# Masked graph attention on one core: who copies the PSUM sums out, in which column order, and when the rows are finished

### What does this kernel compute?

```python
h = jnp.maximum(_layernorm(x), 0.0)
h = (h @ W).reshape(n, heads, head_dim)
src = jnp.einsum('nhd,d->nh', h, a[:head_dim, 0])
dst = jnp.einsum('nhd,d->nh', h, a[head_dim:, 0])
e = src[:, :, None] + dst.T[None, :, :]
e = jnp.where(e > 0, e, 0.2 * e)
e = jnp.where(adj[:, None, :] > 0, e, -9e15)
out = jnp.einsum('nhm,mhd->nhd', softmax(e), h).reshape(n, heads * head_dim)
out = (out - mean(out)) / sqrt(var(out) + 1e-5) * gamma + beta
return x + out
```

### What does the change do?

ScalarE copies the sums of the even tiles out of PSUM and VectorE those of the odd ones, unscaled; the scaling by the coefficients and the additions are done later from SBUF, for four tiles in one operation. The 16 groups of columns are ordered by half, U or V, and head (before: by head, then half and U or V), in the weights and in PSUM. VectorE's copies stand one step later (k = 1), ScalarE's after its signs of step 3, and the ten stages of finishing take every second step from k = 5. The rows are finished in place in `x_res`, which has its own buffer, and the stores move with them.

```diff
-        weights_all = sb("weights", [P, NT, H, WC], fp16)
+        weights_all = sb("weights", [P, NT, 4, H * HA], fp16)
...
+        acc_u = [bank[i][:, 0:3 * H * HA].rearrange("p (m c) -> p m c", c=H * HA) for i in range(IB)]
...
-                    if ub == 12 and b > 0:
+                    if ub == 19 and b > 0:
                         store(b - 1, 0)
-                    if ub == 18 and b > 0:
+                    if ub == 28 and b > 0:
                         store(b - 1, 1)
-                    if ub == 22:
+                    if ub == 30:
 
                         sp.wait_ge(hsum_copied, 1)
                         if b > 0:
-                            sp.wait_ge(y_made_half, b * 2)
+                            sp.wait_ge(y_stored, 2 * 16 * b)
                         sp.dma_start(x_res, xr_v[b]).then_inc(x_res_loaded, 16)
...
-                def add_parts(b, it):
-
-                    dve.wait_ge(acc_copied, b * IB + it + 1)
-                    parts = scaled_sums[:, it % 2].rearrange("p (h z k) c -> p h z (k c)", z=2, k=2)
-                    nc.vector.tensor_tensor(sums[:, it].rearrange("p h k c -> p h (k c)"), parts[:, :, 0], parts[:, :, 1],
-                                            ALU.add).then_inc(parts_added, 1)
-
                 def copy_sums(b):
 
-                    if b > 0:
-                        dve.wait_ge(y_stored, 2 * 16 * b)
-                    for it in range(IB):
+                    for it in range(1, IB, 2):
                         if it < IB - 1:
                             dve.wait_ge(tile_done, b * (IB - 1) + it + 1)
                         else:
                             dve.wait_ge(masks_used, (b + 1) * NT)
-                        if b * IB + it >= 2:
-                            dve.wait_ge(parts_added, b * IB + it - 1)
-                        nc.vector.tensor_tensor(scaled_sums[:, it % 2, 0:FULL], acc[it], over(coefs[:, b * IB + it, 0:FULL], HA), ALU.mult).then_inc(acc_copied, 1)
-                        if it > 0:
-                            add_parts(b, it - 1)
-                    add_parts(b, IB - 1)
+                        nc.vector.tensor_copy(sums[:, it], acc_f[it]).then_inc(odd_copied, 1)
...
                     if stage == 0:
                         dve.wait_ge(y_made_half, b * 2 + q)
-                        dve.wait_ge(parts_added, b * IB + (q + 1) * HB)
-                        last = nc.vector.tensor_tensor(uu, sums[:, its, :, 0], sums[:, its, :, 1], ALU.add)
+                        dve.wait_ge(even_copied, b * HB + (q + 1) * HB // 2)
+                        dve.wait_ge(odd_copied, b * HB + (q + 1) * HB // 2)
+                        LOW = (2 * H - 1) * HA
+                        last = nc.vector.tensor_tensor(hi[:, :, 0:LOW], hi[:, :, 0:LOW], sums[:, its, 2 * H * HA:2 * H * HA + LOW], ALU.add)
                     if stage == 1:
...
+                        hi_m = hi.rearrange("p i (m c) -> p i m c", c=HA)
+                        last = nc.vector.tensor_tensor(hi_m, hi_m, over(coefs[:, b * IB + q * HB:b * IB + (q + 1) * HB], HA), ALU.mult)
                     if stage == 2:
...
+                        last = nc.vector.tensor_tensor(uu, uu, hi[:, :, H * HA:2 * H * HA], ALU.add)
...
                     if b > 0:
-                        if k == 0:
+                        if k == 1:
                             copy_sums(b - 1)
-                        if k == 1:
+                        if k == 4:
                             add_beta(b - 1)
-                        if 2 <= k < 10:
-                            finish_rows(b - 1, 0, k - 2)
-                        if 11 <= k < 19:
-                            finish_rows(b - 1, 1, k - 11)
+                        if 5 <= k < 45 and k % 2 == 1:
+                            finish_rows(b - 1, (k - 5) // 20, (k - 5) % 20 // 2)
...
+                def copy_sums(b):
+
+                    if b > 0:
+                        act.wait_ge(y_made_half, 2 * b)
+                    for it in range(0, IB, 2):
+                        act.wait_ge(tile_done, b * (IB - 1) + it + 1)
+                        nc.scalar.activation(sums[:, it], acc_f[it], ACT.Copy).then_inc(even_copied, 1)
+
                 act.wait_ge(steep_made, 1)
                 for t in range(STEPS):
                     signs(t)
+                    if t >= NT and t % NT == FLUSH_K:
+                        copy_sums(t // NT - 1)
+                copy_sums(BLOCKS - 1)
...
                             if b > 0:
-                                pe.wait_ge(acc_copied, (b - 1) * IB + it + 1)
+                                pe.wait_ge(odd_copied if it % 2 else even_copied, (b - 1) * HB + it // 2 + 1)
...
-                        nc.tensor.matmul(acc[it][:, ::2], edge_cols[:, group % 2, j, cols], w[:, 0:4 * H:2], start=False, stop=False,
+                        nc.tensor.matmul(acc_u[it][:, ::2], edge_cols[:, group % 2, j, cols], weights_all[:, k, ::2], start=False, stop=False,
                                          skip_group_check=True)
                         for h in range(H):
-                            parts = slice(4 * h, min(4 * h + 4, FULL))
                             mB = maskB[:, t % NMASK, h, cols]
-                            last = nc.tensor.matmul(acc[it][:, parts], mB, w[:, parts], start=False, stop=False, skip_group_check=True)
-                        last = nc.tensor.matmul(acc[it][:, FULL - 2], mB, w[:, FULL], start=False, stop=False, skip_group_check=True)
+                            nc.tensor.matmul(acc[it][:, h::H], mB, w[:, h:4 * H - 1:H], start=False, stop=False, skip_group_check=True)
+                        last = nc.tensor.matmul(acc[it][:, 2 * H - 1], mB, w[:, 4 * H - 1], start=False, stop=False, skip_group_check=True)
```

More of the change, by code:

```diff
@@ L79, in bass_gat_preln_kernel @@
     HI = 4
+    FLUSH_K = 3
     GIB = 4
@@ L89, in sem @@
             return ctx.enter_context(nc.semaphore(name))
-        weights_all = sb("weights", [P, NT, H, WC], fp16)
-        weights = weights_all[:, :, :, :].rearrange("p t h (k c) -> p t h k c", c=HA)
+        weights_all = sb("weights", [P, NT, 4, H * HA], fp16)
+        weights = weights_all[:, :, :, :].rearrange("p t m (h c) -> p t m h c", c=HA)
         ADJ = 2 * GJ * P
@@ L109, in bass_gat_preln_kernel @@
         negd = sb("negd", [P, NT, H], fp32)
-        coefs = sb("coefs", [P, NT, H * 4], fp32)
+        coefs = sb("coefs", [P, NT, H * 2], fp32)
         ident = sb("ident", [P, P], fp32)
@@ L159, in bass_gat_preln_kernel @@
         expV = ex[:, NT * H:2 * NT * H].rearrange("p (t h) -> p t h", h=H)
-        scaled_sums = sb("scaled_sums", [P, 2, H * 4, HA], fp32)
         def ln_buffers(region, at):
@@ L175, in ln_buffers @@
             }
+        x_res = sb("x_res", [P, IB, F], fp32)[:, :, :]
+        feat = sb("feat", [P, IB // 2, F], fp32)[:, :, :]
         s_second = hbig[:, 0:H * BI].rearrange("p (h i) -> p h i", i=BI)
@@ L187, in bass_gat_preln_kernel @@
         HB = IB // 2
[L188 to L193, removed]
+        sums = after(IB * (4 * H - 1) * HA).rearrange("p (i m) -> p i m", i=IB)
         row_st = after(6 * HB).rearrange("p (i c) -> p i c", c=6)
@@ L221, in bass_gat_preln_kernel @@
         pmisc = bank[5]
-        FULL = H * 4 - 1
-        acc = [bank[i][:, 0:FULL * HA].rearrange("p (m c) -> p m c", c=HA) for i in range(IB)]
+        GROUPS_ACC = 4 * H - 1
+        acc_f = [bank[i][:, 0:GROUPS_ACC * HA] for i in range(IB)]
+        acc = [acc_f[i].rearrange("p (m c) -> p m c", c=HA) for i in range(IB)]
+        acc_u = [bank[i][:, 0:3 * H * HA].rearrange("p (m c) -> p m c", c=H * HA) for i in range(IB)]
         cols16 = edge_cols[:, :, :, :].bitcast(u16)
@@ L282, in bass_gat_preln_kernel @@
         tile_done = sem("tile_done")
-        parts_added = sem("parts_added")
-        spare_clear = sem("spare_clear")
-        acc_copied = sem("acc_copied")
+        even_copied = sem("even_copied")
+        odd_copied = sem("odd_copied")
         rows_step = sem("rows_step")
@@ L393, in store @@
                 sp.wait_ge(y_made_half, b * 2 + q + 1)
-                sp.dma_start(out_v[b, q], yout[q]).then_inc(y_stored, 16)
+                sp.dma_start(out_v[b, q], x_res[:, q * HB:(q + 1) * HB]).then_inc(y_stored, 16)
             def fast_loads():
@@ L465, in _ @@
             nc.gpsimd.memset(tiny[:, :], 0.0).then_inc(consts_made, 1)
-            nc.gpsimd.memset(scaled_sums[:, :, FULL], 0.0).then_inc(spare_clear, 1)
             nc.gpsimd.memset(mean_rows[:, :, :], 0.0).then_inc(tiny_made, 1)
@@ L509, in _ @@
                     for q in range(2):
-                        pool.wait_ge(rows_step, b * 15 + 1 + q * 7 + 5)
+                        pool.wait_ge(rows_step, b * 19 + 1 + q * 9 + 7)
                         nc.gpsimd.tensor_tensor(row_var, row_mv[:, :, 1], epsc[:, 0:HB], ALU.add).then_inc(var_made, 1)
@@ L677, in _ @@
                             dve.wait_ge(hi_made, g * 2 + (k + 1))
```

(53 more changed lines are left out.)

### Where does the old version spend its time?

How to read it: one execution, slowest core, us unless ns; L and a number is a source line. 1 busy time by engine, 2 the same in 40 slices (tenths; PEclk the granted TensorE clock), 3 DMA queues, 4 the chain that set the end, 5 groups by cost and what they waited for, 6 DMA issues and landing times. The chain is left out here.

```text
span 1766.6 us, 55928 instructions
## 1 busy us (share of the span) xinstructions
PE 1601.0 (91%) x25159; PEld 1493.0 (85%) x25159; DVE 1620.9 (92%) x2228; ACT 1419.9 (80%) x1414; POOL 76.9 (4%) x82
## 2 busy tenths in 40 slices
PE   5708999999998999999998999999998999989994
PEld 5707899889997899889997899888997899979994
DVE  6578799999999999999999999999999999999896
ACT  6457789689896898789996799778996899879890
POOL 4000000010000000010000000000000100000000
PEclk9758999999999999999999999999999999999997
DMA  3328999799997999899996989879987989878940
GB/s 100 117 74 245 240 225 244 183 248 240 235 215 181 268 234 233 204 233 242 240 216 183 265 222 232 224 202 242 239 221 197 255 216 236 225 191 210 238 125 14
DMA packets 370864, 369.00 MB, mean 209 GB/s; under 512 B 275520, under 2 KB 300992, under 8 KB 370624
## 3 DMA queue, kind: packets, MB, share of 16 engines
q1 hardware_dynamic: 369584, 364.89, 81.4%
q10 hardware_dynamic: 1040, 0.52, 0.1%
HBM read 293.80 MB, written 4.46 MB: 169 GB/s over the span
## 5 line engine op out<-in xcount | busy, mean ns | idle before, releaser
L984 PE MATMUL psum<-weights,maskB 128*128 128x132 f16 (+1 forms) x16384 | 1513.8, 217 | 0.0
L984 PEld LDWEIGHTS psum<-weights,maskB 128*128 128x128 fp8e4 x16384 | 1265.6, 96 | 93.0
L979 PE MATMUL psum<-weights,edge_cols 128*128 128x264 f16 x4096 | 1145.5, 280 | 51.4 <-DVE maskB L732 50.5
L879 ACT ACTIVATE below<-s_first,steep 128x1024 fp8e4<-128x1024 f32 x640 | 679.6, 1137 | 127.2 <-DVE maskB L732 122.8
L879 ACT ACTIVATE below<-hbig,steep 128x1024 fp8e4<-128x1024 f32 x640 | 679.8, 1137 | 121.6 <-DVE maskB L732 117.0
L985 PE MATMUL psum<-weights,maskB 128*128 128x33 f16 x4096 | 743.7, 182 | 0.0
L732 DVE TENSOR_TENSOR maskB<-below,edge_cols 128x2048 uint16<-128x2048 uint16 x512 | 623.1, 1217 | 78.2 <-PE psum L985 31.7
L979 PEld LDWEIGHTS psum<-weights,edge_cols 128*128 128x128 fp8e4 x4096 | 403.6, 99 | 60.1 <-DVE maskB L732 59.3
L985 PEld LDWEIGHTS psum<-weights,maskB 128*128 128x128 fp8e4 x4096 | 402.6, 98 | 0.0
L709 DVE TENSOR_SCALAR region<-region 128x2048 uint8<-128x2048 f32 x256 | 312.9, 1223 | 10.8 <-DMA region<-in_adj_dram 10.7
L718 DVE TENSOR_SCALAR below<-s_first,negd 128x1024 uint8<-128x1024 f32 x384 | 274.8, 743 | 0.0
(11 more groups left out here) (84 smaller groups left out, 319.4 us busy)
## 6 DMA issues: line engine op xcount, KB each, us to landing
region<-in_adj_dram SPq DMA_DIRECT2D x256, 1024.0 KB, 8.1
s_first<-sd_scratch SPq DMA_DIRECT2D x4, 2048.0 KB, 10.6
hbig<-sd_scratch SPq DMA_DIRECT2D x4, 2048.0 KB, 9.7
edge_cols<-region SPq DMA_TRANSPOSE x256, 7.9
hbig<-in_x_dram SPq DMA_DIRECT2D x8, 512.0 KB, 7.6
out_dram<-hbig SPq DMA_DIRECT2D x16, 256.0 KB, 4.2
weights<-in_x_dram SPq DMA_DIRECT2D x7, 512.0 KB, 7.3
weights<-in_x_dram ACTq DMA_DIRECT2D x1, 512.0 KB, 4.6
```

The costliest lines, as they stand in the source:

```text
L879: last = nc.scalar.activation(below[:, t % DEEP, h], s_rows[b % 2][:, h], ACT.Sigmoid, bias=steep[:, k:k + 1, h], scale=-STEEP, saturate=F ...
L979: nc.tensor.matmul(acc[it][:, ::2], edge_cols[:, group % 2, j, cols], w[:, 0:4 * H:2], start=False, stop=False, skip_group_check=True)
L984: last = nc.tensor.matmul(acc[it][:, parts], mB, w[:, parts], start=False, stop=False, skip_group_check=True)
```

### What were the times without the change?

| | before |
|---|---|
| time, median of 3 runs | 1768.7 us (1768.38 to 1772.23) |
| profiled execution | 1768.23 us, span 1766.6 us |
| mean granted TensorE clock | 0.968 |
| PE busy | 1601.0 us (91%), 25159 matmuls |
| DVE busy | 1620.9 us (92%) |
| ACT busy | 1419.9 us (80%) |
| POOL busy | 76.9 us (4%) |
| DMA | 369.00 MB, mean 209 GB/s |

### Did it help?

The edit saved 2.6% of the run time.

The median goes from 1768.57 to 1722.85 us (1719.59 to 1724.67): a ratio of 0.9735, 95% interval 0.9715 to 0.9754, 45.7 us less. The profiled execution took 1722.38 us, with a span of 1720.6 us and a granted clock of 0.972.

A forecast was written before the change was run, and what follows sets the result against it. The prediction took TensorE as the bound away from boundaries, with 13.5 us lost in each 200.4 us block; finishing keeps 4 to 5, so 9 us at seven boundaries, 63 us, gives 1706 us, 1684 to 1736 in 8 of 10 cases.

The forecast's parts named there:

- TensorE sets the pace away from the boundaries: Away from block boundaries TensorE is busy without a gap, 661 matmuls in 40 us, while VectorE has 3.7 us to spare.
- Nearly no wait at the boundary: At the block boundary, where 8.8 us a block were lost in the 40 us behind it, TensorE would hardly wait.
- The overlap: At the boundary, VectorE two masks and ScalarE four signs ahead, both copy while TensorE works through its last step.
- Finishing still starves TensorE by 4 to 5 us a block: Over 40 steps of a block, some 14 us of finishing against VectorE's 10.6 us to spare; TensorE loses 4 to 5 us.
- A gain of 9 us at each of seven boundaries: Of 13.5 us lost a block, all but finishing's 4 to 5 us is won back: 9 us at seven boundaries, 63 us.
- The tail counts nothing: In the tail, copies shared by two engines save about what the two larger stages add; no gain counted.
- The strongest way to slower: Mask products in 33-column pieces might cost 16 ns more each, 262 us over 16384, near 1968 us; slower given 0.05.

The follow-up runs named there:

- run 223: Not a follow-up run: 132 columns in four pieces of 33, in place of one run (one unbroken piece), took 223 ns in place of 220 ns.

### Why was the prediction right on the side and 17 us short?

**The main cause of the gain** is that TensorE no longer stops at the block boundary, because VectorE's turn there is short. Before, VectorE scaled and added eight tiles, one each 1.11 us, some 9 us in which it made no mask; TensorE stood between the tiles and then waited for masks, and 8.8 us of its work were missing in the 40 us behind a boundary. Now VectorE makes four plain copies in 2.4 us, ScalarE four more beside it, and TensorE goes from one block to the next with hardly a stop. TensorE's waits for the copies fell from 11.6 to 1.0 us, and the stretch of 20 us around a boundary went from 222 to 329 matmuls (332 is full pace).

That the short turn is the cause is seen from kernels with parts of the change. In the first 14 us of the seven new blocks TensorE's waits sum to 31.2 us before and 1.0 us now. They stay with the new column order alone (30.4 us) and with VectorE's old turn one step later (24.9 us). They are gone in every kernel with plain copies: with VectorE copying all eight tiles (1.4 us), with the finishing not spread (0.4 us) and with the copies put back to their old step (0). In time, the column order alone gave 7 us. A kernel with everything changed but VectorE copying all eight tiles, in 4.7 us, took 25 us less than that one, and sharing the copies with ScalarE gave the last 15 us, about as much as VectorE's 2.3 us less at seven boundaries. The 25 us hold the plain copies, the later step and the spreading together: finishing not spread took 7 us more, and the step was worth 10 us in the kernel before and 4 us, within the noise, in the changed one. Plain copies were not run without the other two, so how the 25 us divide stays open.

**TensorE sets the pace away from the boundaries** held for the later part of a block alone. Before, TensorE was full from some 80 us behind a boundary on; now it is full from some 140 us on. Until then, with the finishing spread over 40 steps, stretches of 307 and 323 matmuls in 20 us lie among full ones while VectorE is full.

**Nearly no wait at the boundary** held, with the 1.0 us above. The overlap was not quite the one forecast: ScalarE began its copies 2.0 to 2.3 us ahead of the new block's first product, within TensorE's last step, but VectorE did so (1.6 us ahead) at two of seven boundaries. At the other five it began within 0.8 us of that product, and TensorE took the tiles nearly as they were copied.

**Finishing still starves TensorE by 4 to 5 us a block** held in size, partly by luck. The forecast's own terms, 14 us of work and 10.6 us that VectorE has to spare, leave 3.4 us and not 4 to 5. The work was undersized too: the ten stages and the beta took 16.1 us a block (112.7 us in seven), since small operations cost more than their share of elements (128 elements took 337 ns, where 674 ns for 495 would give 174). At 332.3 matmuls in 20 us, 3088 of them take 185.9 us and a block now takes 194.0, so 8.1 us are lost. Without six of the row loads a block took (1341.5 - 2.2) / 7 = 191.3 us, so 5.4 us stay; that all of them fall to finishing was not tested by leaving it out.

**"A gain of 9 us at each of seven boundaries"** is the step that failed: a block went from 200.4 to 194.0 us, which is 6.4 us. The prediction found 13.5 us lost in a block, saw 8.8 of them behind the boundary, and gave all the rest to the boundary and the finishing. A third taker was there, which the sum put at nothing: the 2 MB of scores loaded for the next block's rows hold up the transposes of the edges, and VectorE waits for these some 50 us behind the boundary. With six of these loads left out the kernel took 21 us less (16 to 27 by the two intervals), 3.5 us for each. At this place VectorE's waits grew beside the change, to 1.60 to 3.66 us in six blocks from at most 1.89 us before. The transposes did not get slower: the longest behind each load took 6.5 to 8.3 us before and 6.5 to 7.6 now. VectorE is ready for them sooner, 21.2 to 22.1 us behind the load in place of 23.0 to 23.1, and with the finishing not spread, where it is ready after 24.0 to 24.9 us, five of the six waits are gone. What the loads cost in the kernel before was not run. The 21 us of the six loads, less the 7 us that the column order gave without having been counted, bring the forecast of 1706 to 1720 us; 1722.85 was measured.

**The tail counts nothing** held. From the start of TensorE's last product to the end of the span it was 24.2 us before (1742.4 to 1766.6) and is 23.5 us now (1697.1 to 1720.6): the two larger stages take back most of what the shorter copies save.

**The strongest way to slower**, mask products that write pieces of 33 columns at 16 ns more each, did not come: their group went from 217 to 219 ns, while the edge product in two runs in place of eight fell from 280 to 273 ns, and the pace of the stream rose from 330.5 to 332.3 matmuls in 20 us. The 16 ns were also read too large: 217 ns is a mean over products of 132 columns (220 ns) and of 99 (208 ns), so the start product, 233 ns for 132 columns in pieces, stood 13 ns above its like. It went to 223 ns when its pieces were joined, and the mask products of 132 columns from 220 to 223 ns when theirs were parted.

### What carries over to other kernels?

Where two engines run at nearly the same pace, look at the job that one of them does between stages while the other stands: cut it to what frees the shared resource (a plain copy out of PSUM, shared with a third engine), and do the arithmetic later from SBUF. Before giving all lost time to the stop that you can see, go through the block stretch by stretch for stretches in which no engine is full, for such a loss survives the change and can grow as the rest gets faster. Parts that are measured by taking them away need not add up.

### What did the runs show of the hardware?

The grouping of a product's columns moved its price a little both ways: 264 columns in two runs in place of eight took 273 in place of 280 ns, and 132 columns in four pieces of 33 in place of one run 223 in place of 220 ns. Together a tile's six products went from 6 x 20000 / 330.5 = 363.1 to 6 x 20000 / 332.3 = 361.1 ns. The Trainium skill, "TensorE: Matmul & The Clock Gate", section "Wait — 56ns, not 53.3ns?", has products back to back at columns / 2.4 GHz plus about 2.5 ns each; an estimate by it for these 792 columns in six products (264, three of 132, 99 and 33) is 330 + 15 = 345 ns. The traces lie 4.7% above it now and 5.2% before.

The same 495 fp32 sums took ScalarE 583 ns out of PSUM and VectorE 664 ns. The Trainium skill, "VectorE: DVE Perf Modes", section "Specifications", says that ScalarE sits closer to PSUM; ScalarE's shorter time fits that, but no run here tells nearness from other differences between the two engines.

A late transpose cost TensorE more than its wait where the granted clock fell behind it. In the changed kernel the stretch with VectorE's 3.66 us wait (970 to 990 us) shows 247 matmuls and a clock of 0.91, that is, a part of it at 1.2 GHz; in the stretch with the 3.37 us wait the clock held at 1.00, with 273 matmuls. The length of one stop does not decide it: TensorE stood 3.71 us in the first and 3.42 us in the second, and between 1350 and 1370 us the clock fell to 0.91 (246 matmuls) with stops of 0.93 and 2.39 us.

```profile
770.00:790.00 20.00, 16.58 (x273) 15.71 (x271) 16.63 (x24) 15.24 (x15) 4.28 (x2) 1.00 1.00 252
...
970.00:990.00 20.00, 16.29 (x247) 15.24 (x246) 17.26 (x26) 15.57 (x15) 4.28 (x2) 0.91 0.94 257
```
